# Moving the masks of the jobs, silu(0) with h(1), and z(0) to other places in three engine queues

## The chip, the cores and the metric

The kernel runs on one core of one Trainium2 chip. The metric is the device time of one execution, in microseconds; before the change the median of three runs is 196.71 us (196.63 to 196.82). TensorE multiplies matrices into PSUM; VectorE, ScalarE and GpSimd work element by element; SyncE only issues DMAs. Each engine works off its own queue in order, and they wait for one another by semaphores.

## The reference

2048 tokens of 512 elements are normalised; each goes to one of four experts by its token number, and an expert is one 512 x 512 context matrix W used three times. The result is added with a gate; then a second norm and a product with a weight quantised to fp8 follow, added with a second gate.

```python
h = layernorm(x)
for e in range(4):
    g = silu(h @ W[e].T);  u = h @ W[e].T
    y = (g * u) @ W[e]           # einsum('bsf,df->bsd', g * u, W[e])
    out = where(expert_ids == e, y, out)
x = x + tanh(g_xattn) * out
h2 = layernorm(x)
x = x + tanh(g_ffn) * scaled_mm(quant_e4m3(h2), quant_e4m3(weight))
```

## The kernel before, in words

The tokens are sorted by expert first, so that 16 tiles of 128 sorted tokens are gathered by GpSimd (`gather`, L342). A tile that holds tokens of two experts is worked on twice: there are 19 jobs, a job being one tile with one expert. Which tile and expert a job has is known only at run time (`job_e`, L824 to L829).

**Experts.** To keep precision with 16-bit operands, W is split into a high part `w_hi` and a low part `w_lo`, in four chunks k of 128 rows each. The split wants a scale per expert: ScalarE squares the chunks (`squares`, L616), TensorE sums them (`row_norms`, L426), VectorE makes the scale bits from that (`w_scaling`, L799: `row_sq` L802, `half_i`, `half_f`, `w_bits` L810), ScalarE writes `w_hi` (`w_high`, L623), VectorE `w_lo` (`w_low`, L854). Expert 0 and 1 are prepared ahead of the jobs, expert 2 in job 1, expert 3 in job 2.

**Norm of a tile i.** VectorE takes statistics (`stats_first` L865, `var_first` L871 and L873), GpSimd raises to the power -1/2 (`rstd_first` L352), VectorE makes the shift (`shift_first` L881), ScalarE writes h (`norm_first` L640). In GpSimd's queue the three first rstd stand between the 16 gathers, behind the gathers 4, 7 and 11 (L405 to L409).

**Job j.** TensorE transposes h (`transpose_h`, L449), ScalarE copies the high part (`hT_high` L614), VectorE writes the low part (`hT_low` L886); TensorE multiplies three products (`up`: L458, L462 and L466 for the first four jobs); ScalarE takes silu (`silu` L654), and z = silu(a) * a is made by VectorE in job 0 (`z_of` L894). In jobs 1 to 3 GpSimd makes it (L373) from `sg` and a copy `az` that ScalarE writes behind silu (L656). TensorE transposes z (L504), ScalarE and VectorE split it (`zT_high` L665, `zT_low` L899), TensorE multiplies by W again (`down`), and VectorE adds the product times `job_mul` to the tile (`add_y` L907).

**Tables of the jobs.** The factors of a job are tables over all 19 jobs: `job_inv_a` and `job_z_mul` (`product_tables`, L841) for the first product, and `job_mul` (`result_table`, L847) for the result. For `job_mul` the masks are needed (`masks`, L957): whether a slot of the tile belongs to the job's expert, times tanh of the gate, times the choice of expert (seven instructions, L960 to L969), and at its end the tables of the experts 0 and 1.

**Order.** All three queues are written out by hand. On ScalarE ahead of the jobs: w_high(0), the squares of expert 1, norm_first(0), hT_high(0), norm_first(1), w_high(1) in full; then job 0: silu(0), hT_high(1), two chunks of squares(2), zT_high(0), norm_first(2), the other two chunks. On VectorE ahead of the jobs (L1027 to L1043): w_low(0) chunk by chunk among the statistics of tiles 0 and 1, shift_first(0), hT_low(0), shift_first(1), w_scaling(1), product_tables(1), statistics of tile 2, and three chunks of w_low(1); then job 0: z_of(0), hT_low(1), the last chunk of w_low(1), shift_first(2), masks(), zT_low(0).

Of the kernel before, what the change touches and what calls it, by code (L numbers as in the profile page):

```python
# [43 lines left out]
def gated_experts_kernel(nc, x, ids, ctx_t, g_x, g_f, wf_t, out):  # L44
    T, D = x.shape
    E = ctx_t.shape[0]
    K = D // P
# [7 lines left out]
    with ExitStack() as stack:  # L55
# [173 lines left out]
        def w_scale(e, n):  # L229
            return w_bits[:, e, n:n + 1].bitcast(F32)  # L230
# [5 lines left out]
        def block_of(t, i):  # L236
            return t[:, bass.ds(i * D, D)]

        def w_block(t, e, k):
            return t[:, bass.ds(e * (K * D) + k * D, D)]  # L240
# [364 lines left out]
        def _(act):  # L605
# [6 lines left out]
            def hT_high(i):  # L612
                act.wait_ge(hT_done, i + 1)
                act.activation(block_of(hT_hi, i), hT_ps[:, :], ACT.Copy).then_inc(hT_hi_done, 1)  # L614

            def squares(e, chunks=range(K)):  # L616

                act.wait_ge(w_loaded[e], 16)
                for k in chunks:
                    act.activation(w_block(w_lo, e, k).bitcast(BF16), w_block(w32, e, k), ACT.Square)\  # L620
                        .then_inc(squares_done, 1)

            def w_high(e):  # L623
                act.wait_ge(w_scales, e + 1)
                for k in range(K):
                    act.activation(w_block(w_hi, e, k), w_block(w32, e, k), ACT.Copy, scale=w_scale(e, S_W))\  # L626
                        .then_inc(w_hi_done, 1)

# [14 lines left out]
            def norm_second(i):  # L643
                act.wait_ge(nmr2_done, i + 1)
                act.activation(block_of(h2, i), block_of(x1, i), ACT.Identity, bias=nmr2[:, :], scale=rstd2[:, :])\  # L645
                    .then_inc(h2_done, 1)

            def silu(j):
                act.wait_ge(a_done, j + 1)
                if isinstance(j, int) and j < E:  # L650
                    act.wait_ge(job_scales, 2 * (j + 1))
                if not isinstance(j, int) or j > 0:
                    act.wait_ge(z_done, j)
                act.activation(sg[:, :], a_ps[:, :], ACT.Silu, scale=job_inv_a[:, bass.ds(j, 1)]).then_inc(silu_done, 1)  # L654
                if z_on_pool(j):
                    act.activation(az[:, :], a_ps[:, :], ACT.Copy, scale=job_z_mul[:, bass.ds(j, 1)])\  # L656
                        .then_inc(az_done, 1)
# [9 lines left out]
            def job(j):  # L667
                fixed = isinstance(j, int)
                if not fixed or j < JOBS:
                    silu(j)  # L670
                if j + 1 < BY_DMA:
                    hT_high(j + 1)
                if fixed and j == 0:
                    squares(2, range(2))
                if fixed and 1 <= j and j + 1 < E:
                    w_high(j + 1)
                if not fixed or j > E:
                    norm_second(j - E - 1)
                if not fixed or j < JOBS:
                    zT_high(j)  # L680
                for i in [2] if j == 0 else first_in(j):
                    norm_first(i)
                if fixed and j == 0:
                    squares(2, range(2, K))
                if fixed and j == 1:
                    squares(3)
                if fixed and WF_SCALED <= j < WF_SCALED + K:
                    wf_scaling(j - WF_SCALED)
# [19 lines left out]
            squares(1, range(1, K))  # L708
            hT_high(0)
            norm_first(1)  # L710
            w_high(1)
            for j in range(TILES + E + 1):
                job(j)
                if j == E:
# [38 lines left out]
        def _(dve):  # L753
# [93 lines left out]
            def result_table(e):  # L847
                if e > 0:
                    dve.wait_ge(job_factors, e)
                add_expert(job_mul, job_of, e, INV_Y).then_inc(job_factors, 1)  # L850
# [3 lines left out]
            def w_low(e, chunks=range(K)):  # L854
                for k in chunks:
                    dve.wait_ge(w_hi_done, K * e + k + 1)
                    dve.scalar_tensor_tensor(out=w_block(w_lo, e, k), in0=w_block(w32, e, k), scalar=w_scale(e, S_W),  # L857
                                             in1=w_block(w_hi, e, k), op0=ALU.mult, op1=ALU.subtract)\
                        .then_inc(w_lo_done, 1)
# [16 lines left out]
            def shift_first(i):  # L876

                dve.wait_ge(rstd1_done, i + 1)
                if not isinstance(i, int) or i > 0:
                    dve.wait_ge(h_done, i)  # L880
                dve.scalar_tensor_tensor(out=nmr1[:, :], in0=mv1[:, 0:1], scalar=-1.0, in1=rstd1[:, :],  # L881
                                         op0=ALU.mult, op1=ALU.mult).then_inc(nmr1_done, 1)
# [74 lines left out]
            def masks():  # L957


                routed(dve.scalar_tensor_tensor(out=job_slot[:, :], in0=job_e[:, :], scalar=-float(P),  # L960
                                                in1=iota_slot[:, :], op0=ALU.mult, op1=ALU.add))
                routed(dve.tensor_scalar(slot_e[:, :], job_slot[:, :], start[:, 1:2], None, ALU.is_ge))
                for e in range(2, E):
                    routed(dve.scalar_tensor_tensor(out=slot_e[:, :], in0=job_slot[:, :], scalar=start[:, e:e + 1],
                                                    in1=slot_e[:, :], op0=ALU.is_ge, op1=ALU.add))
                routed(dve.tensor_tensor(mask[:, :], slot_e[:, :], job_e[:, :], ALU.is_equal))
                dve.wait_ge(tanh_done, 1)
                routed(dve.tensor_scalar(mask[:, :], mask[:, :], tg[:, 0:1], None, ALU.mult))
                routed(dve.tensor_tensor(job_of[:, :, :], job_is[:, :, :],  # L969
                                         mask[:, :].unsqueeze(1).to_broadcast([P, E, JOBS]), ALU.mult))  # L970
                result_table(0)
                result_table(1)

            def job(j):


                fixed = isinstance(j, int)
                new = first_in(j)
                if new:
                    stats_first(new[0])  # L980
                if fixed and j == TILES + E:
                    for n, op in enumerate([ALU.max, ALU.min]):
                        dve.tensor_reduce(ends[:, n:n + 1], block_of(x1, TILES - 1), AX.X, op).then_inc(rmax_done, 1)
                if E < j and j != JOBS:
                    shift_second(j - E - 1)
                if new:
                    var_first(new[0])
                if fixed and j < JOBS and not z_on_pool(j):
                    z_of(j)
                if fixed and 1 <= j and j + 1 < E:  # L990
                    w_scaling(j + 1)
                    w_low(j + 1, [0])
                if E + 1 < j and j != JOBS:
                    max_second(j - E - 2)
                if j == JOBS - 1:
                    max_second(j - E - 1)
                if j + 1 < BY_DMA:
                    hT_low(j + 1)
                if fixed and j == 0:
                    w_low(1, [3])  # L1000
                    shift_first(2)
                    masks()
                if fixed and 1 <= j and j + 1 < E:
                    shift_first(j + 2)
                    w_low(j + 1, range(1, K))
                    product_tables(j + 1)
                    result_table(j + 1)
                if not fixed or 1 <= j <= JOBS:
                    add_y(j - 1)
                if j == JOBS - 1:  # L1010
                    zT_low(j)
                if j == JOBS:
                    shift_second(j - E - 1)
                if E - 1 <= j and new:
                    shift_first(new[0])
                if not fixed or E <= j < TILES + E:
                    stats_second(j - E)
                if j < JOBS - 1:
                    zT_low(j)
                if not fixed or E <= j < TILES + E:  # L1020
                    var_second(j - E)
                for i in new[1:]:
                    stats_first(i)
                    var_first(i)
                    shift_first(i)
# [2 lines left out]
            stats_first(0)  # L1028
            var_first(0)
            w_low(0, [1])  # L1030
            shift_first(0)
            w_low(0, [2])
            stats_first(1)
# [6 lines left out]
            stats_first(2)  # L1040
            w_low(1, [0])
            var_first(2)
            w_low(1, [1, 2])  # L1043
            for j in range(TILES + E + 1):
                job(j)
                if WF_MAX <= j < WF_MAX + 2:
# [87 lines left out]
```

## Time and profile before

| | before |
|---|---|
| median of three runs | 196.71 us |
| the profiled execution | 196.66 us |
| its span, first to last instruction | 194.8 us |
| busy TensorE / VectorE / ScalarE / GpSimd | 156.2 / 151.0 / 112.0 / 83.0 us |
| mean granted TensorE clock | 0.977 |

The span is one profiled execution, and all times below count from its start. Busy time says little about the end, as the stages have different limits: the set-up and the first jobs take some 50 us, the jobs last to about 148 us, the quantised product follows, and GpSimd scatters the result at the end. "idle before <-releaser" behind a row is how long the engine stood still ahead of it and which instruction ended that.

### The profile page before, as it was taken

Reading aid. Unit: us, or ns where it says so; the run is one execution under the profiler, and the core shown is the slowest. Engines: PE = TensorE matmul, PEld = TensorE weight load, DVE = VectorE, ACT = ScalarE, POOL = GpSimd, SP = SyncE. Lnnn points to the kernel's source line nnn. Section 1 sums busy time; section 2 is a strip of 40 time slices with the busy share of each in tenths; the row PEclk is TensorE's granted clock in tenths of the full one; section 3 lists DMA queues with packets and bytes.
Section 4 is the critical chain, followed back from the end, with each engine's and each line's share of the span. In section 5 each row is a group of like instructions: output and inputs, shape, how many; then the busy total and the mean of one; then the engine's idle time right before and its main releaser. Section 6 shows DMA issues by size and latency. Waiting matters only on the chain.

```text
span 194.8 us, 3253 instructions
## 1 busy us (share of the span) xinstructions
PE 156.2 (80%) x822; PEld 80.3 (41%) x828; DVE 151.0 (77%) x346; ACT 112.0 (57%) x166; POOL 83.0 (43%) x117
## 2 busy tenths in 40 slices
PE   0151969799999799899999899999978799999300
PEld 0110435244555344444444445545433487765000
DVE  2876799898766799899998888677686698999600
ACT  3256698597342855767797644334322698977500
POOL 8258887512311443224456685111102003588770
PEclk9999999999999999999999999999999999999955
DMA  0937998400000221122211211000000001133351
GB/s 3 359 125 191 377 400 273 113 2 0 0 3 0 56 54 30 27 54 57 54 29 40 44 27 27 3 0 0 2 5 0 0 0 57 54 162 162 162 217 54
DMA packets 15440, 15.68 MB, mean 80 GB/s; under 512 B 10816, under 2 KB 11328, under 8 KB 15424
## 3 DMA queue, kind: packets, MB, share of 16 engines
q1 hardware_dynamic: 12576, 7.09, 12.1%
q0 software_dynamic: 2560, 8.39, 12.0%
q8 instruction: 8, 0.13, 0.3%
q14 instruction: 8, 0.07, 0.1%
q10 hardware_dynamic: 288, 0.00, 0.1%
HBM read 8.92 MB, written 4.19 MB: 67 GB/s over the span
## 4 chain that ended last, share of the span: by engine, by line
PE 35%; DVE 29%; issue 14%; POOL 12%; ACT 5%; DMA 1%; DVEq 1%; POOLq 0%
PE four_ps L466 9%; PE four_ps L458 9%; PE four_ps L475 9%; POOL out L365 6%; POOL x L342 3%; DVE zT_lo L899 3%; PE four_ps L504 3%; DVE bn L865 3%; DVE bn L913 2%; DVE w_lo L857 2%; PE q_ps L578 2%; DVE x L907 2%; DVE z L894 1%; DMA ids_s<-in_ids 1%; POOL rstd L352 1%
## 5 line engine op out<-in xcount | busy, mean ns | idle before, releaser
L360 POOL TENSOR_TENSOR rstd<-var,minus_half 128x1 f32<-128x1 f32 x16 | 8.8, 550 | 49.8 <-DVE var L921 49.8
L365 POOL DMA_INDIRECT out<-x,token_of x16 | 20.1, 1255 | 19.9 <-DVE x L1090 15.9
L458 PE MATMUL four_ps<-w_hi,hT_hi 128*128 x76 | 21.4, 393 | 1.4 <-ACT w_hi L626 1.3
L665 ACT ACTIVATE zT_hi<-four_ps 128x512 f16<-128x512 f32 x19 | 11.3, 595 | 18.2 <-PE four_ps L504 18.2
L654 ACT ACTIVATE sg<-four_ps,job_inv_a 128x512 f32<-128x512 f32 x19 | 12.9, 679 | 13.7 <-PE four_ps L475 12.5
L342 POOL DMA_INDIRECT x<-in_x,token_of x16 | 17.4, 1091 | 7.1 <-issue 4.2
L458 PE MATMUL four_ps<-w_hi,zT_hi 128*128 x76 | 19.5, 379 | 1.1 <-DVE x L907 1.1
L645 ACT ACTIVATE w<-x,nmr,rstd 128x512 f32<-128x512 f32 x16 | 13.0, 810 | 12.8 <-DVE nmr L927 12.4
L466 PE MATMUL four_ps<-w_lo,hT_hi 128*128 x76 | 19.7, 381 | 0.0
L475 PE MATMUL four_ps<-w_hi,zT_lo 128*128 x76 | 19.5, 379 | 0.0
L466 PE MATMUL four_ps<-w_lo,zT_hi 128*128 x76 | 19.5, 379 | 0.0
L907 DVE SCALAR_TENSOR_TENSOR x<-four_ps,job_mul,x 128x512 f32 x19 | 14.2, 746 | 6.2 <-PE four_ps L475 6.1
L504 PE MATMUL four_ps<-ident,z 128*128 128x128 f32 x76 | 12.1, 281 | 5.2 <-DVE z L894 4.9
L599 PE MATMUL four_ps<-wf_q,qT 128*128 128x512 bf16 x60 | 15.1, 379 | 0.8 <-ACT qT L727 0.6
L475 PE MATMUL four_ps<-w_hi,hT_lo 128*128 x60 | 15.4, 379 | 0.0
L640 ACT ACTIVATE h<-x,nmr,rstd 128x512 f32<-128x512 f32 x16 | 12.9, 804 | 3.5 <-DVE nmr L881 3.5
L894 DVE SCALAR_TENSOR_TENSOR z<-four_ps,job_z_mul,sg 128x512 f32<-128x512 f32 x16 | 12.0, 749 | 3.4 <-ACT sg L654 3.4
L352 POOL TENSOR_TENSOR rstd<-var,minus_half 128x1 f32<-128x1 f32 x16 | 8.9, 556 | 12.7 <-DVE var L873 12.6
L899 DVE TENSOR_TENSOR zT_lo<-four_ps,zT_hi 128x512 f16<-128x512 f32 x19 | 13.1, 690 | 0.6
L626 ACT ACTIVATE w_hi<-w,w_bits 128x512 f16<-128x512 f32 x16 | 10.2, 711 | 5.8 <-DVE w_bits L810 5.8
L504 PEld LDWEIGHTS four_ps<-ident,z 128*128 128x128 f32 x76 | 8.5, 140 | 11.7 <-DVE z L894 9.1
L857 DVE SCALAR_TENSOR_TENSOR w_lo<-w,w_bits,w_hi 128x512 f16<-128x512 f32 x16 | 11.6, 750 | 1.8 <-ACT w_hi L626 1.7
(146 smaller groups left out, 316.7 us busy)
## 6 DMA issues: line engine op xcount, KB each, us to landing
w<-in_ctx_t SPq DMA_DIRECT2D x4, 1024.0 KB, 9.4
wf<-in_wf_t SPq DMA_DIRECT2D x1, 512.0 KB, 15.1
x<-in_x,token_of POOLq DMA_INDIRECT x16, 5.7
out<-x,token_of POOLq DMA_INDIRECT x16, 2.9
hT_hi<-h_row SPq DMA_TRANSPOSE x9, 2.3
hT_lo<-h_row SPq DMA_TRANSPOSE x9, 2.3
ids_s<-in_ids SPq DMA_DIRECT2D x1, 8.0 KB, 2.9
g_s<-in_g_x ACTq DMA_DIRECT2D x1, 0.5 KB, 2.7
```

The source lines that it names most:

```text
L342: pool.indirect_dma_start(block_of(x1, i), None, x, bass.IndirectOffsetOnAxis(ap=token_of[:, i:i + 1], axis=0), bounds_check=T - 1).then_i ...
L365: pool.indirect_dma_start(out, bass.IndirectOffsetOnAxis(ap=token_of[:, i:i + 1], axis=0), block_of(x1, i), None, bounds_check=T - 1).then ...
L458: pe.matmul(ps, lhs_hi(k), w_block(w_hi, expert, k), start=(k == 0), stop=False)
L466: mm = pe.matmul(ps, lhs_hi(k), w_block(w_lo, expert, k), start=False, stop=(first is not None and k == K - 1))
L475: mm = pe.matmul(ps, lhs_lo(k), w_block(w_hi, expert, k), start=False, stop=(k == K - 1))
L504: mm = pe.transpose(zT_ps[:, k * P:(k + 1) * P], z[:, k * P:(k + 1) * P], ident[:, :])
L599: mm = pe.matmul(four_ps[:, i % 4 * D:(i % 4 + 1) * D], qT[:, i % NF, k * P:(k + 1) * P], wf_q[:, k * D:(k + 1) * D], start=(k == 0), stop ...
L645: act.activation(block_of(h2, i), block_of(x1, i), ACT.Identity, bias=nmr2[:, :], scale=rstd2[:, :])\
L857: dve.scalar_tensor_tensor(out=w_block(w_lo, e, k), in0=w_block(w32, e, k), scalar=w_scale(e, S_W), in1=w_block(w_hi, e, k), op0=ALU.mult, ...
L894: dve.scalar_tensor_tensor(out=z[:, :], in0=a_ps[:, :], scalar=job_z_mul[:, j:j + 1], in1=sg[:, :], op0=ALU.mult, op1=ALU.mult).then_inc(z ...
L899: dve.tensor_tensor(zT_lo[:, :], zT_ps[:, :], zT_hi[:, :], ALU.subtract).then_inc(zT_lo_done, 1)
L907: dve.scalar_tensor_tensor(out=block_of(x1, tile), in0=y_ps[:, :], scalar=job_mul[:, bass.ds(j, 1)], in1=block_of(x1, tile), op0=ALU.mult, ...
```

## The change

Nothing is computed differently; three things are moved in the queues of ScalarE and VectorE. GpSimd, TensorE and SyncE have the same programs as before.

1. `masks()` loses the two result tables at its end, and its seven instructions go ahead of `shift_first(0)` on VectorE. The two result tables stay in job 0, where the masks were.
2. On ScalarE `w_high(1)` is split: two chunks ahead of job 0, the other two behind silu(0) and hT_high(1).
3. On VectorE the chunks 1 and 2 of `w_low(1)` move from ahead of job 0 to behind z_of(0) and hT_low(1), where chunk 3 was.

```diff
-            def w_high(e):
+            def w_high(e, chunks=range(K)):
                 act.wait_ge(w_scales, e + 1)
-                for k in range(K):
+                for k in chunks:
...
-                if fixed and j == 0:
+                if j == 0:
+                    w_high(1, range(2, K))
                     squares(2, range(2))
...
             norm_first(1)
-            w_high(1)
+            w_high(1, range(2))
...
                 routed(dve.tensor_tensor(job_of[:, :, :], job_is[:, :, :],
                                          mask[:, :].unsqueeze(1).to_broadcast([P, E, JOBS]), ALU.mult))
-                result_table(0)
-                result_table(1)
...
-                if fixed and j == 0:
-                    w_low(1, [3])
+                if j == 0:
+                    w_low(1, range(1, K))
                     shift_first(2)
-                    masks()
+                    result_table(0)
+                    result_table(1)
...
             w_low(0, [1])
+            masks()
             shift_first(0)
...
             w_low(1, [0])
             var_first(2)
-            w_low(1, [1, 2])
```

## Rows read from the trace of the kernel before

**Rows 1.** The page: busy time, share of the span and instructions by engine

```profile
PE 156.2 (80%) x822; PEld 80.3 (41%) x828; DVE 151.0 (77%) x346; ACT 112.0 (57%) x166; POOL 83.0 (43%) x117
```

**Rows 2.** The chain of waits, 8 to 52 us: start, length, engine and line

```profile
35.00 1.12 DVE w_bits L810
```

**Rows 3.** Timeline of VectorE: start, length, instruction, [idle before <-releaser]

```profile
16.33 0.74 DVE L857 SCALAR_TENSOR_TENSOR w_lo<-w,w_bits,w_hi 128x512 f16<-128x512 f32 x1
...
18.60 0.16 DVE L881 SCALAR_TENSOR_TENSOR nmr<-mv,rstd 128x1 f32<-128x1 f32 x1 [1.53 <-POOL rstd L352]
...
23.08 0.16 DVE L881 SCALAR_TENSOR_TENSOR nmr<-mv,rstd 128x1 f32<-128x1 f32 x1 [0.71 <-POOL rstd L352]
...
24.25 0.22 DVE L810 SCALAR_TENSOR_TENSOR w_bits<-scale_coef,half_f,scale_off 128x4 int32<-128x4 f32 x1
...
27.85 0.74 DVE L894 SCALAR_TENSOR_TENSOR z<-four_ps,job_z_mul,sg 128x512 f32<-128x512 f32 x1
...
29.11 0.74 DVE L857 SCALAR_TENSOR_TENSOR w_lo<-w,w_bits,w_hi 128x512 f16<-128x512 f32 x1
29.77 0.16 DVE L881 SCALAR_TENSOR_TENSOR nmr<-mv,rstd 128x1 f32<-128x1 f32 x1
29.85 0.17 DVE L960 SCALAR_TENSOR_TENSOR job_slot<-job_e,iota_slot 128x19 f32<-128x19 f32 x1
...
31.63 0.48 DVE L837 TENSOR_SCALAR job_mul<-job_of,w_bits 128x19 f32<-128x19 f32 x1
...
32.30 0.68 DVE L899 TENSOR_TENSOR zT_lo<-four_ps,zT_hi 128x512 f16<-128x512 f32 x1
...
33.91 0.68 DVE L802 TENSOR_REDUCE row_sq<-q_ps 128x1 f32<-128x512 f32 x1
...
36.97 0.75 DVE L857 SCALAR_TENSOR_TENSOR w_lo<-w,w_bits,w_hi 128x512 f16<-128x512 f32 x1 [0.86 <-ACT w_hi L626]
...
44.10 0.43 DVE L810 SCALAR_TENSOR_TENSOR w_bits<-scale_coef,half_f,scale_off 128x4 int32<-128x4 f32 x1
```

**Rows 4.** Timeline of ScalarE, columns as above

```profile
24.51 2.56 ACT L626 ACTIVATE w_hi<-w,w_bits 128x512 f16<-128x512 f32 x4 [0.42 <-DVE w_bits L810]
26.98 0.67 ACT L654 ACTIVATE sg<-four_ps,job_inv_a 128x512 f32<-128x512 f32 x1
...
29.96 0.81 ACT L640 ACTIVATE h<-x,nmr,rstd 128x512 f32<-128x512 f32 x1
30.68 1.14 ACT L620 ACTIVATE w_lo<-w 128x512 bf16<-128x512 f32 x2
...
33.09 0.60 ACT L614 ACTIVATE hT_hi<-four_ps 128x512 f16<-128x512 f32 x1
36.15 2.56 ACT L626 ACTIVATE w_hi<-w,w_bits 128x512 f16<-128x512 f32 x4 [2.46 <-DVE w_bits L810]
...
39.09 0.80 ACT L640 ACTIVATE h<-x,nmr,rstd 128x512 f32<-128x512 f32 x1
```

**Rows 5.** Timeline of GpSimd, columns as above

```profile
17.98 0.59 POOL L352 TENSOR_TENSOR rstd<-var,minus_half 128x1 f32<-128x1 f32 x1
...
28.85 0.57 POOL L352 TENSOR_TENSOR rstd<-var,minus_half 128x1 f32<-128x1 f32 x1
...
33.77 1.02 POOL L342 DMA_INDIRECT x<-in_x,token_of  x1 [0.30 <-issue]
34.80 1.28 POOL L373 TENSOR_TENSOR z<-az,sg 128x512 f32<-128x512 f32 x1
...
43.24 1.26 POOL L373 TENSOR_TENSOR z<-az,sg 128x512 f32<-128x512 f32 x1 [6.64 <-ACT az L656]
```

**Rows 6.** Timeline of TensorE, columns as above

```profile
23.56 1.91 PE L462 MATMUL four_ps<-w_hi,hT_lo 128*128 x4
25.27 1.18 PE L466 MATMUL four_ps<-w_lo,hT_hi 128*128 x4
...
32.39 0.81 PE L431 MATMUL q_ps<-w_lo,ones_bf 128*128 128x512 bf16 x3
```

## Prediction

> **What bounds the kernel now.** I read the page first: no engine is busy throughout, TensorE least idle with 80% [rows 1], so the sum has to come from the stage that the change touches, the set-up of jobs 0 to 3 (16 to 50 us). There the chain of waits shows which engine ends last: from the shift at 23.08 us [rows 3] it lies on VectorE, almost without a gap, until w_bits of expert 2 at 35.00, which takes 1.12 us [rows 2]; ScalarE sits idle for 2.46 us until that result and starts w_high(2) at 36.15 [rows 4]. Then the timelines, engine by engine. VectorE's shows two things. First, ahead of tile 0's shift it is idle for 1.53 us, and ahead of tile 1's for 0.71 us, both ended by GpSimd's rstd; these shifts don't come sooner if VectorE does less [rows 3]. Second, w_bits, which takes 0.22 us where nothing disturbs it, took 1.12 at 35.00 and 0.43 at 44.10 [rows 2, 3]; GpSimd's z ran from 34.80 to 36.08 and from 43.24 to 44.50 [rows 5], and both times w_bits ended within 0.04 us of z's end. So w_scaling(2) on VectorE stands behind z(1) on GpSimd, and z(1) began when the last gather (33.77 + 1.02 [rows 5]) left GpSimd's queue, with its operands there since the end of az (before 33.2, where hT_high(2) follows [rows 4]). What decides is therefore whether w_bits(2) comes before 34.80 or after.
>
> **Masks ahead of shift_first(0).** From the first of the seven instructions at 29.85 to the first result table at 31.63 they take 1.78 us [rows 3]; the tables stay in job 0. Moved behind w_lo(0, 1), which ends at 16.33 + 0.74 = 17.07, with the start 0.08 before that end as successive VectorE instructions have it (nmr at 29.77 with 0.16, next at 29.85), they fill 16.99 to 18.77; the shift was at 18.60 [rows 3]. So 1.53 of the 1.78 is hidden by the wait for rstd(0), and the shift is 0.17 us late. Waiting behind it: norm_first(0) on ScalarE, transpose_h(0) and up(0) on TensorE. The added wait inside the masks (tanh) is for work that ScalarE does ahead of w_high(0), so it is over. On VectorE itself the 0.17 vanishes in the 0.71 us ahead of the next shift, which waits for GpSimd's queue. Unknown is whether the masks and rstd(0) (17.98, 0.59 us [rows 5]) hold each other up: from the nearest row, w_lo at 29.11 beside rstd(2) at 28.85 took its usual 0.74 [rows 3, 5], so I take nothing; the other end is the whole 0.59. Less than 0.17 isn't possible unless the seven run faster.
> Here a rule of the Trainium skill speaks against the change: "SBUF — State Buffer", section "Who interferes with whom", says that a VectorE instruction with two SBUF inputs and a GpSimd instruction that reads SBUF exclude each other, and that the later one waits out the earlier one. The trace agrees for w_bits beside z (1.12 for 0.22), not for w_lo beside rstd (0.74). By the rule the masks' two-input instructions would meet rstd(0), and the sum would lose up to the 0.59 above.
>
> **silu(0) and h(1) inside w_high(1).** up(0) ends at 25.27 + 1.18 = 26.45 [rows 6], now 26.62. ScalarE runs two of the four w_hi chunks from 24.51 (some half of the 2.56 [rows 4]) to 25.8, then waits 0.8 us; the queue behind it (h(1)'s copy, the other two chunks, squares(2), zT_high(0), norm_first(2)) waits along. silu(0) starts some 0.04 behind up(0) (a semaphore's way: rstd(0) ends at 18.57, the shift starts at 18.60), at 26.66 instead of 26.98 [rows 4], and is done at 27.33. So z(0) runs at 27.35 instead of 27.85: 0.50 early [rows 3]. That alone is worth nothing, as z(1) on GpSimd is pinned to 34.80 by the gathers. Bounds of up(0): its matmuls came at 0.43 us each (four in 1.91) and only in the last group faster [rows 6]; if the last four stay at the slow pace, up(0) ends another 4 x 0.21 = 0.85 later, if the pace rises when it did, the 0.17 shrinks to some 0.1. I take 0.17, the plain shift.
>
> **z(0) ahead of w_low(1, 1 to 3).** VectorE waits for silu(0) until 27.35. Then z and hT_low(1) take 29.11 - 27.85 = 1.26, three w_lo 3 x 0.66 (29.11 to 29.77) [rows 3]: the w_lo's start at 28.61, the last ends at 30.67, and shift_first(2) is at 30.59, 0.82 later than before. up(1) wants the last w_lo only in its third group of matmuls, near 31.0: covered. Who waits: norm_first(2), 30.79 instead of 29.96, and behind it the last two squares(2), done 0.72 + 1.14 later at 32.65 instead of 31.82 [rows 4]. TensorE's last norm matmul (some 0.38: three in 0.81 [rows 6] at a pitch of 0.22) ends at 33.05. VectorE meanwhile goes from the shift through the two tables (0.5 to 0.7: 31.63 to 32.30) and 1.61 us (32.30 to 33.91) more [rows 3]: free at 32.7 to 32.9. So row_sq(2) is at 33.09, ended by the norms, 0.82 earlier than 33.91; w_bits follows 35.00 - 33.91 = 1.09 later, at 34.18, done at 34.41. It is ahead of z(1) by 0.62, so it isn't held.
>
> **What is late next.** ScalarE's silu(1), az and hT_high(2) end at most 1.87 behind squares(2) (33.09 + 0.60 - 31.82 [rows 4]), at 34.5; w_high(2) starts there instead of 36.15 and ends at 37.1 instead of 38.7. w_lo(2, 0) could start at 35.2, but has two SBUF inputs, as w_bits has, and z(1) is running. If held, it starts between 35.9 (w_bits' end less its own 0.22) and 36.1, against 36.97: 0.87 to 1.07 early, I take 1.0. If not held, shift_first(3) is next, at the end of rstd(3) behind z(1), 34.80 + 1.28 + 0.57 = 36.6, against 36.97 + 0.66 + 0.60 = 38.2: 1.6 early. TensorE's transposes of z(1) stay behind its end at 36.08, and up(2) then finds all w_hi there. From w_lo(2, 0) to w_bits(3) VectorE is busy without a gap, so w_bits(3) comes at 43.1. norm_first(3) starts at 37.4 instead of 39.09 [rows 4], which brings squares(3), silu(2) and z(2) forward by 1.67: z(2) runs 41.57 to 42.83 [rows 5] and is out of the way of w_bits(3), which takes 0.22 instead of 0.43. w_hi(3) starts 1.0 + 0.2 = 1.2 us earlier, and up(3) and all after it hang on that; nothing behind (gathers end by 34.8) is tied to a fixed time, so the later stages shift as they are.
> Sum: 196.66 (the profiled execution; span 194.8, 1.86 around it, 0.05 below the median 196.71) - 1.2 = 195.46. On the median, **195.5 us**. Own range: 194.9 to 196.1, where the low end has w_lo not held and the high end z(1) starting 0.6 earlier with w_bits(2) stuck behind it (its end then moves with it, so 0.6 is left).
>
> **Rivals.**
> Bigger gain: w_lo(2, 0) isn't held by z(1). For it: w_lo beside rstd(2) wasn't. Against it: both w_bits. VectorE is 1.6 early, w_bits(3) lands inside z(2) and ends with it near 42.83 against 44.53: 1.7 in all, 195.0 us. Chance 0.12.
> No change: w_bits(2) is late by over 0.62 and falls behind z(1) once more, ends at 36.1 as before, and nothing behind it moves: 196.7 us, give or take 0.2. It needs two of the bounds above together, or up(0) at its slow pace alone (0.85). Against it: the idle times that absorb them. This is also the case that the change doesn't do what it says: earlier z(0), same end. Chance 0.18.
> Slower: the three w_lo's, now back to back from 28.61, shut out GpSimd's rstd(2), due at 28.85, to their end at 30.67. It is then 1.8 late, and so are the gathers behind it and z(1), at 36.6 and done by 37.9; rstd(3) ends at 38.4 and so shift_first(3) is at 38.4 against 38.2: 0.2 slower. It decides from 1.6 us of delay in GpSimd's queue. If the masks delay rstd(0) by up to 0.59 too, the loss is 0.8: 196.9 to 197.5, middle 197.2 us. Against it: in the rows neither hurt the other (29.11 beside 28.85), though there rstd began before w_lo. Chance 0.11. The rule of the Trainium skill named above ("SBUF — State Buffer", "Who interferes with whom") gives just this result if w_lo holds the port first.
>
> **How the numbers follow.** Forecast 0.59, bigger gain 0.12, no change 0.18, slower 0.11. The likeliest gives 195.5. The range has to take in the bigger gain and no change: 194.8 to 196.9, leaving out the slower case and some edges. About 0.2% (0.39 us) is what a measurement of this kernel can tell from no change: faster 0.59 + 0.12 = 0.71, same 0.18, slower 0.11.
>
> **What would show it.** Right, step by step: masks between 17.0 and 18.8 with the shift at 18.8; silu(0) near 26.7 with ScalarE idle ahead of it; z(0) near 27.35; shift_first(2) near 30.6; w_bits(2) of 0.22 us, ended before z(1) starts; w_lo(2, 0) long, ended with z(1); w_bits(3) of 0.22; w_hi(3) near 43.35 against 44.56. Wrong: w_bits(2) of over a microsecond again (no change), rstd(2) starting at 30.7 or z(1) past 35.5 (slower), up(0) still running at 27.0 (the chain too late), or an early stage that gains 1.2 while the jobs after 50 us give it back.

## The result and the profile after

The changed kernel takes **195.47 us** (median of 20 executions), the kernel before 196.63 us (20 executions): 1.16 us less. The ratio of the means is 0.996, 95% interval 0.9943 to 0.9977, which is 0.74 us. The medians lie further apart than the means because the times of the changed kernel fall into groups: 13 of the 20 at 195.31 to 195.75, two at 196.2, one at 196.73, and four at 197.36 to 197.52, which is slower than the kernel before.

Two executions are read below. One took 195.39 us (span 193.5, experiment 5) and, by its time, stands for the commonest group; the other took 196.22 us (span 194.5). They tell more together than either alone.

The timeline of VectorE in the execution of 195.39 us, as in [rows 3] (line numbers of VectorE are one higher than before); start, length, instruction, [idle before <-releaser]:

```profile
18.47 0.24 DVE L970 TENSOR_TENSOR job_of<-job_is,mask 128x76 f32<-128x76 f32 x1
18.75 0.16 DVE L882 SCALAR_TENSOR_TENSOR nmr<-mv,rstd 128x1 f32<-128x1 f32 x1
...
26.49 0.74 DVE L895 SCALAR_TENSOR_TENSOR z<-four_ps,job_z_mul,sg 128x512 f32<-128x512 f32 x1
...
27.74 2.07 DVE L858 SCALAR_TENSOR_TENSOR w_lo<-w,w_bits,w_hi 128x512 f16<-128x512 f32 x3
...
32.41 0.69 DVE L803 TENSOR_REDUCE row_sq<-q_ps 128x1 f32<-128x512 f32 x1 [0.44 <-PE q_ps L431]
...
33.51 0.22 DVE L811 SCALAR_TENSOR_TENSOR w_bits<-scale_coef,half_f,scale_off 128x4 int32<-128x4 f32 x1
34.59 2.07 DVE L858 SCALAR_TENSOR_TENSOR w_lo<-w,w_bits,w_hi 128x512 f16<-128x512 f32 x1 [0.86 <-ACT w_hi L626]
...
37.18 0.14 DVE L882 SCALAR_TENSOR_TENSOR nmr<-mv,rstd 128x1 f32<-128x1 f32 x1
...
43.03 0.22 DVE L811 SCALAR_TENSOR_TENSOR w_bits<-scale_coef,half_f,scale_off 128x4 int32<-128x4 f32 x1
```

GpSimd in the same execution, as in [rows 5]:

```profile
28.52 1.05 POOL L352 TENSOR_TENSOR rstd<-var,minus_half 128x1 f32<-128x1 f32 x1
...
33.77 1.02 POOL L342 DMA_INDIRECT x<-in_x,token_of  x1 [0.30 <-issue]
34.81 1.28 POOL L373 TENSOR_TENSOR z<-az,sg 128x512 f32<-128x512 f32 x1
...
41.52 1.27 POOL L373 TENSOR_TENSOR z<-az,sg 128x512 f32<-128x512 f32 x1 [4.45 <-ACT az L656]
```

ScalarE in the same execution, as in [rows 4]:

```profile
25.71 0.67 ACT L654 ACTIVATE sg<-four_ps,job_inv_a 128x512 f32<-128x512 f32 x1
...
33.76 2.56 ACT L626 ACTIVATE w_hi<-w,w_bits 128x512 f16<-128x512 f32 x4 [0.30 <-DVE w_bits L811]
...
43.28 2.56 ACT L626 ACTIVATE w_hi<-w,w_bits 128x512 f16<-128x512 f32 x4 [0.98 <-DVE w_bits L811]
```

TensorE in the same execution, up(0) as in [rows 6] and, at 48.34, the first transpose behind up(3):

```profile
21.99 1.43 PE L458 MATMUL four_ps<-w_hi,hT_hi 128*128 x4
...
24.12 1.03 PE L466 MATMUL four_ps<-w_lo,hT_hi 128*128 x4
...
48.34 0.65 PE L449 MATMUL four_ps<-ident,h 128*128 128x128 f32 x4 [0.21 <-issue]
```

The reader is to see four things. w_bits(2) takes 0.22 us at 33.51, not 1.12 [rows 2], and ends 1.08 us ahead of z(1). The wait has a new owner: w_lo(2, 0), 0.74 us where nothing disturbs it, takes 2.07 and ends at 36.66, 0.57 behind the end of z(1) (34.81 + 1.28 = 36.09): it has waited z(1) out and then done its own work. From there VectorE is ahead by about a microsecond: the shift of tile 3 is at 37.18, where the prediction had 38.2 for the kernel before, and w_high(3) is 1.28 us early (44.56 - 43.28). And that is the whole gain: the transpose at 48.34 is 1.28 earlier than its row in the trace of the kernel before,

```profile
49.62 0.65 PE L449 MATMUL four_ps<-ident,h 128*128 128x128 f32 x4 [0.21 <-issue]
```

and the span is 1.3 shorter (194.8 - 193.5). Nothing is given back later.

The same rows in the execution of 196.22 us. TensorE, then VectorE, then GpSimd:

```profile
22.07 1.91 PE L458 MATMUL four_ps<-w_hi,hT_hi 128*128 x4
...
25.48 1.28 PE L466 MATMUL four_ps<-w_lo,hT_hi 128*128 x4
...
49.27 0.65 PE L449 MATMUL four_ps<-ident,h 128*128 128x128 f32 x4 [0.21 <-issue]
```

```profile
27.52 0.75 DVE L895 SCALAR_TENSOR_TENSOR z<-four_ps,job_z_mul,sg 128x512 f32<-128x512 f32 x1 [0.85 <-ACT sg L654]
...
34.52 1.25 DVE L811 SCALAR_TENSOR_TENSOR w_bits<-scale_coef,half_f,scale_off 128x4 int32<-128x4 f32 x1
```

```profile
28.63 0.58 POOL L352 TENSOR_TENSOR rstd<-var,minus_half 128x1 f32<-128x1 f32 x1
...
34.46 1.28 POOL L373 TENSOR_TENSOR z<-az,sg 128x512 f32<-128x512 f32 x1
```

Here the matmuls of up(0) keep the pace of 0.43 us (1.91 for four) until the third group; up(0) ends at 25.48 + 1.28 = 26.76, where the other execution had 24.12 + 1.03 = 25.15. z(0) is 1.03 later, w_bits(2) 1.01 later, and it is held as before. What is left of the gain, 49.62 - 49.27 = 0.35, is z(1) starting 0.34 earlier than in [rows 5].

### The profile page after: what moved, and what is told of

The parts are those of the page before. It is cut to its first block, busy times and chain, and to the rows that moved or that the text cites. A ratio compares the mean times of both kernels' runs of the same rounds, so it can differ in the third digit from the quotient of the medians.

```text
span 194.5 us, 3260 instructions
## 1 busy us (share of the span) xinstructions
PE 156.6 (81%) x828; PEld 80.3 (41%) x828; DVE 151.0 (78%) x346; ACT 111.9 (58%) x166; POOL 82.7 (43%) x117
## 4 chain that ended last, share of the span: by engine, by line
PE 40%; DVE 26%; issue 11%; POOL 8%; ACT 6%; DMA 4%; DVEq 1%; SPq 0%; POOLq 0%
PE four_ps L458 10%; PE four_ps L466 10%; PE four_ps L475 9%; POOL out L365 6%; DMA w<-in_ctx_t 4%; PE four_ps L504 3%; DVE bn L914 2%; DVE zT_lo L900 2%; DVE bn L866 2%; PE q_ps L431 2%; DVE w_lo L858 2%; PE q_ps L578 2%; DVE z L895 2%; PE four_ps L449 1%; DVE x L908 1%
```

## The experiments

Two questions had to be told apart. First, is it the meeting of w_bits(2) with z(1) that decides, and from which distance? Second, which part of the change moves w_bits(2): the masks, the order around silu(0) and z(0), or both? The kernels ran in three groups, each beside the kernel before, whose medians there were 196.76, 196.80 and 196.72 us.

**1. The masks alone**: the kernel before, with the masks moved and nothing else.

```diff
+            masks()
             shift_first(0)
...
                     shift_first(2)
-                    masks()
+                    result_table(0)
+                    result_table(1)
```

> The kernel before with the masks alone moved ahead of tile 0's shift (the two result tables stay in job 0); silu(0), w_high(1), z(0) and w_low(1) as before. Theory: the gain is a race between w_bits(2) on VectorE and z(1) on GpSimd, and the masks alone bring w_bits forward: VectorE is then free near 32.0 us and row_sq(2) waits for the norm matmuls (near 33.3), so w_bits(2) starts near 34.4, with z(1) near 34.5 to 34.8. Time 195.4 where w_bits is first, 196.2 where it is not: median under 196.0. Rival (the earlier z(0) is what pays, and the masks on VectorE were hidden): 196.6, as before.

Measured: 196.81 us, ratio 1.0001 (0.9988 to 1.0013). VectorE, then z(1) from GpSimd's timeline:

```profile
33.21 0.69 DVE L802 TENSOR_REDUCE row_sq<-q_ps 128x1 f32<-128x512 f32 x1 [1.28 <-PE q_ps L431]
...
34.31 1.78 DVE L810 SCALAR_TENSOR_TENSOR w_bits<-scale_coef,half_f,scale_off 128x4 int32<-128x4 f32 x1
...
34.79 1.27 POOL L373 TENSOR_TENSOR z<-az,sg 128x512 f32<-128x512 f32 x1
```

VectorE got its time back, as expected: it waits 1.28 us for the norms. But the expected gain did not come: w_bits(2) starts 0.48 us **ahead** of z(1)'s row, would need 0.22, and ends with z(1) all the same. This was the first sign that the boundary is not at z(1)'s row.

**2. The order alone**: the changed kernel with the masks back in job 0.

```diff
             w_low(0, [1])
-            masks()
             shift_first(0)
...
                     shift_first(2)
+                    masks()
                     result_table(0)
```

> The changed kernel with the masks put back into job 0, between shift_first(2) and the two result tables; w_high(1) split around silu(0), z(0) ahead of three chunks of w_low(1). Theory: VectorE reaches row_sq(2) some 1.8 us later than in the changed kernel, near 34.7, and w_bits(2) near 35.8, behind the start of z(1); it ends with z(1) or just after, at 35.8 to 36.1: 196.3 to 196.8. Rival (z(0) half a microsecond earlier is worth that much by itself): 196.1 or less.

Measured: 196.76 us, ratio 1.0005 (0.9993 to 1.0017).

```profile
35.70 0.57 DVE L811 SCALAR_TENSOR_TENSOR w_bits<-scale_coef,half_f,scale_off 128x4 int32<-128x4 f32 x1
...
34.97 1.27 POOL L373 TENSOR_TENSOR z<-az,sg 128x512 f32<-128x512 f32 x1
```

As expected: z(0) is early (27.29), the masks fill what that gave, and w_bits(2) waits out the end of z(1). Neither part alone gains anything that these runs can tell from nothing.

**3. z(1) later**: the changed kernel, with a memset (128 x 512, 0.54 us) on GpSimd ahead of z(1).

```diff
             def job(j):
+                if j == 1:
+                    pool.memset(spare[:, :], 0.0)
                 if z_on_pool(j):
```

> The changed kernel with one fill of 128x512 (some 0.5 us, nothing reads it) on GpSimd just ahead of z(1). Theory of the race: z(1) then starts near 34.9, w_bits(2) (34.5) always is first and takes 0.22 us, although z(1) itself is later; w_lo(2, 0) is held by z(1) in its place: 195.4 to 195.8 in every execution, none in a group at 196.2. Rival (the spread of the changed kernel's times has nothing to do with this pair): the same spread, and the median later by up to 0.5 us.

Measured: 195.83 us (six of seven executions at 195.72 to 196.0), ratio 0.9949 (0.9933 to 0.9965). The profiled execution is the seventh, of 197.86 us. Its VectorE and GpSimd:

```profile
34.43 1.82 DVE L814 SCALAR_TENSOR_TENSOR w_bits<-scale_coef,half_f,scale_off 128x4 int32<-128x4 f32 x1
...
34.46 0.54 POOL L378 MEMSET spare<- 128x512 f32 x1
34.95 1.27 POOL L374 TENSOR_TENSOR z<-az,sg 128x512 f32<-128x512 f32 x1
```

w_bits(2) again starts first, 0.52 us ahead, and again is held to z(1)'s end. As the memset starts with it, this run alone can't say which of GpSimd's two instructions held it. The other six have no trace; their 0.4 us above the changed kernel's 195.39 is what a z(1) that much later should cost w_lo(2, 0), if it is held.

**4. w_bits with one input**: the changed kernel, with the one instruction of w_bits, which reads three tables, written as four that each read one.

```diff
-                dve.scalar_tensor_tensor(out=w_bits[:, e, :], in0=scale_coef[:, :], scalar=half_f[:, e:e + 1],
-                                         in1=scale_off[:, :], op0=ALU.mult, op1=ALU.add).then_inc(w_scales, 1)
+                for n, (coef, off) in enumerate(SCALES):
+                    ins = dve.tensor_scalar(w_bits[:, e, n:n + 1], half_f[:, e:e + 1], float(coef), float(off * ONE),
+                                            ALU.mult, ALU.add)
+                ins.then_inc(w_scales, 1)
```

> The changed kernel with w_bits written by four VectorE instructions with one input from memory each (the four constants are immediates) in place of one instruction with two inputs. Theory: what holds w_bits beside z(1) is its second input, so these are not held wherever they fall: w_bits(2) takes 0.2 to 0.4 us and ends near 34.9 although z(1) runs, w_bits(3) likewise; then w_hi(2) starts near 34.9: 195.3 to 195.6 in every execution. Rival (any VectorE instruction, or any small one, is held by z): w_bits(2) ends with z(1) near 35.7 and the time is 196.2.

Measured: 195.56 us (195.13 to 195.66), ratio 0.9932 (0.9915 to 0.9949). w_bits(2) takes 0.34 us at 33.67, w_lo(2, 0) is held for 1.95. No more than the changed kernel's commonest group has, as it must be if that group's w_bits(2) is free already.

**5. The changed kernel once more**, for its trace (above) and its place beside the runs of this group.

> The changed kernel as it is, for a second trace. Theory (two groups of executions): TensorE's matmuls of up(0) go over from 0.43 to 0.22 us each at a point that differs between executions, and silu(0), which now stands right behind up(0), follows it. Where up(0) ends near 25.9 us, z(0) comes at 26.6 and w_bits(2) starts at 33.7, over a microsecond ahead of z(1), takes 0.22 us, and the time is 195.4; where it ends after 26.4, z(0) comes after 27.2, w_bits(2) after 34.3 and ends with z(1) near 35.8: 196.2. The trace shows one of these pairs whole. Rival (the groups come from a later stage): up(0)'s end and the time don't go together.

Measured: 195.39 us (195.35 to 195.73, and one of 196.6), ratio 0.9941 (0.9921 to 0.9962).

**6. w_bits with one input in the kernel before**: the diff of experiment 4, nothing moved.

> The kernel before with nothing moved, only w_bits written by four VectorE instructions with one input from memory each. Theory: w_bits(2) starts at 35.0 as before but ends at 35.35 instead of 36.11, w_hi(2) starts at 35.4; w_lo(2, 0) is held by z(1) to 36.1 instead of starting at 36.97; w_bits(3) isn't held either: 195.7 to 196.0 without any move. Rival (the hold is hidden by other work): 196.7.

Measured: 196.1 us, ratio 0.997 (0.9953 to 0.9988); one of the twelve executions took 578.02 us, has no trace and stays unexplained. Of the other eleven, seven took 195.76 to 196.21 us and four 196.71 to 197.09, as long as the kernel before; none of the four was traced. VectorE, then z(1), in an execution of 196.21 us:

```profile
35.17 0.34 DVE L811 TENSOR_SCALAR w_bits<-half_f 128x1 int32<-128x1 f32 x4
...
34.99 1.28 POOL L373 TENSOR_TENSOR z<-az,sg 128x512 f32<-128x512 f32 x1
```

With the place unchanged, w_bits(2) now runs in the middle of z(1) in 0.34 us, as w_bits(3) does beside z(2). The form of the instruction has changed along with its inputs, but a row of experiment 5 tells these apart: hT_low, which has two tensor inputs like w_bits, but one of them in PSUM, where all that w_bits reads lies in SBUF (the buffers made by `sb` in the kernel), runs at 50.13 inside z(3) (49.56 to 50.83) and takes its usual 0.68 us. So it is the second input from SBUF, not the work on VectorE, that made 1.12 of 0.22. On the medians the hold by itself costs the kernel before 0.7 us (196.8 - 196.1).

**7. A busy TensorE**: the changed kernel, with 14 matmuls ahead of up(0), whose results nobody reads.

```diff
+            busy(10)
             row_norms(1, 0)
+            busy(4)
             transpose_h(0)
```

> The changed kernel with 14 matmuls of 128x512 that nothing reads on TensorE ahead of up(0), in time in which it waits (10 ahead of the first norm matmul of expert 1, 4 behind it). Theory: TensorE is then at its fast pace for all of up(0), which ends near 24.7 us instead of 25.9 to 26.8; silu(0) follows the two chunks of w_hi at 25.9, z(0) at 26.6, w_bits(2) at 33.7: every execution is in the fast group, 195.3 to 195.5, none at 196.2. Rival: up(0) keeps its slow matmuls, or the times still fall into the same groups.

Measured: 196.02 us, ratio 0.9959 (0.9937 to 0.9981): six of twelve executions at 195.21 to 195.45, six at 196.59 to 196.66. The profiled one (195.45) has up(0) at the faster pace throughout:

```profile
22.05 1.03 PE L458 MATMUL four_ps<-w_hi,hT_hi 128*128 x4 [0.22 <-ACT hT_hi L620]
```

up(0) ends at 24.81, yet silu(0) is at 25.80 (25.71 in experiment 5): it then stands behind the two w_hi chunks instead. So the pace of up(0) is worth nothing below the 25.15 of the commonest group. What the other half of the executions lose 1.3 us by, no trace shows; experiment 10 has a candidate.

**8. silu(0) back**: the changed kernel with w_high(1) whole ahead of silu(0), as before.

```diff
                 if j == 0:
-                    w_high(1, range(2, K))
                     squares(2, range(2))
...
-            w_high(1, range(2))
+            w_high(1)
```

> The changed kernel with ScalarE's part undone: w_high(1) in full ahead of silu(0), while the masks stay moved and z(0) still stands ahead of three chunks of w_low(1). Theory: silu(0) is at 27.0 and z(0) at 27.85 in every execution, w_bits(2) follows near 34.8 and is held by z(1) every time: 196.1 to 196.7, no execution near 195.4. Rival (the masks and z(0) carry the gain, silu(0) is a detail): 195.4 to 195.8.

Measured: 196.42 us (196.26 to 196.97), ratio 0.9981 (0.9969 to 0.9993).

```profile
27.79 0.75 DVE L894 SCALAR_TENSOR_TENSOR z<-four_ps,job_z_mul,sg 128x512 f32<-128x512 f32 x1 [1.07 <-ACT sg L654]
...
34.79 1.25 DVE L810 SCALAR_TENSOR_TENSOR w_bits<-scale_coef,half_f,scale_off 128x4 int32<-128x4 f32 x1
```

up(0) had the faster pace early here (it ends at 25.52), but silu(0) stands behind w_hi until 27.09. z(0) is 1.3 us later than in experiment 5, and so is w_bits(2), which is held. The traced execution is one of the two slowest (196.96 us); none of the eleven came near 195.4.

**9. The masks alone, w_bits with one input**: experiment 1 with the diff of experiment 4.

> The kernel before with the masks alone moved, and w_bits written by four VectorE instructions with one input from memory each; silu(0), w_high(1), z(0) and w_low(1) stay as before. Theory: the reorder around silu(0) and z(0) is of use only because it takes w_bits(2) out of the reach of z(1); where w_bits can't be held, the masks alone do it: w_bits(2) ends near 34.7, w_lo(2, 0) is held by z(1) to about 36.1 as in the changed kernel: 195.3 to 195.7. Rival (the earlier z(0) has a worth of its own): 196.0 or more.

Measured: 195.5 us (195.47 to 195.81), ratio 0.994 (0.9927 to 0.9953).

```profile
27.90 0.74 DVE L896 SCALAR_TENSOR_TENSOR z<-four_ps,job_z_mul,sg 128x512 f32<-128x512 f32 x1
...
34.38 0.34 DVE L811 TENSOR_SCALAR w_bits<-half_f 128x1 int32<-128x1 f32 x4
35.58 1.13 DVE L859 SCALAR_TENSOR_TENSOR w_lo<-w,w_bits,w_hi 128x512 f16<-128x512 f32 x1 [0.86 <-ACT w_hi L626]
```

The masks alone, worth nothing in experiment 1, are worth the whole 1.2 us once w_bits(2) can't be held. z(0) is as late as before, and up(0) was slow in this execution. The order around silu(0) and z(0) is then not needed at all; in the changed kernel its only use is to carry w_bits(2) out of z(1)'s reach.

**10 and 11. w_bits(2) at chosen places**: experiment 7 with a reduction ahead of w_bits(2), over 256 columns in the first and 512 in the second; its result isn't used.

```diff
+                if e == 2:
+                    dve.tensor_reduce(spare[:, :], x1[:, 0:512], AX.X, ALU.max)
                 dve.scalar_tensor_tensor(out=w_bits[:, e, :], ...
```

> The changed kernel with the 14 idle-time matmuls on TensorE (so that up(0) ends early every time) and one reduction of 128x256 on VectorE just ahead of w_bits(2), whose result nothing reads; w_bits(2) then starts near 33.9 instead of 33.6, some 0.95 us ahead of the row of z(1) and just behind the start of the last gather. Theory (GpSimd holds the port for z from the moment that z is next in its queue, which is while the last gather runs): w_bits(2) is held to about 36.1 and takes 2.2 us; span near 194.8. Rival of the prediction (the one that starts first goes first): w_bits takes 0.22 us, span near 193.5 to 193.7.

> As the run with 128x256, with a reduction of 128x512: w_bits(2) near 34.2, some 0.65 us ahead of the row of z(1), the place that the prediction gave it. Theory: held to about 36.1, 1.9 us long, span near 194.8. Rival of the prediction: 0.22 us, span near 193.6 to 193.9.

Measured: 196.91 us with 256 columns, ratio 0.9997 (0.9983 to 1.0011), one of eight executions at 195.65, the others at 196.8 to 197.1. With 512 columns 196.91 us, all eight within 0.03, ratio 1.0011 (1.0001 to 1.0021). The second one's VectorE and GpSimd:

```profile
33.50 0.69 DVE L819 TENSOR_REDUCE spare<-x 128x1 f32<-128x512 f32 x1
34.10 2.01 DVE L820 SCALAR_TENSOR_TENSOR w_bits<-scale_coef,half_f,scale_off 128x4 int32<-128x4 f32 x1
...
33.76 1.02 POOL L343 DMA_INDIRECT x<-in_x,token_of  x1 [0.30 <-issue]
34.80 1.28 POOL L374 TENSOR_TENSOR z<-az,sg 128x512 f32<-128x512 f32 x1
```

This settles the boundary for the forecast: w_bits(2) at 34.10, 0.70 us ahead of z(1)'s row, takes 2.01 us. It isn't the gather beside it that holds it. In the same trace w_bits(0), the same instruction, stands as far inside a gather; behind that one comes another gather (14.25) instead of z(1), and it takes 0.22 us:

```profile
13.30 0.22 DVE L820 SCALAR_TENSOR_TENSOR w_bits<-scale_coef,half_f,scale_off 128x4 int32<-128x4 f32 x1
...
12.93 1.01 POOL L343 DMA_INDIRECT x<-in_x,token_of  x1 [0.31 <-issue]
```

The run with 256 columns gives no answer to its own question, where the boundary lies between a start 0.70 us ahead (held) and one 1.30 us ahead (free, 33.51 against 34.81). In its profiled execution up(1) came at the slow pace, so w_bits(2) was at 35.10, inside z(1); the one execution of 195.65 us, which a free w_bits(2) would fit, has no trace. TensorE's timeline there, and the row of 28 to 31 us by stretches (start:end, length, busy us and count of PE, PEld, DVE, ACT and POOL, granted clock, DMA share, GB/s):

```profile
27.39 0.75 PE L505 MATMUL four_ps<-ident,z 128*128 128x128 f32 x4 [2.12 <-DVE z L904]
27.94 1.91 PE L459 MATMUL four_ps<-w_hi,hT_hi 128*128 x4
```

```profile
28.00:31.00 3.00, 3.00 (x9) 1.04 (x8) 2.96 (x8) 2.63 (x6) 2.71 (x3) 0.50 1.04 377
```

TensorE had finished up(0) early and stood still for 2.12 us ahead of the transposes; then the granted clock was 0.50, its lower level of 1.2 GHz, and four matmuls took 1.91 us instead of 1.03. The wait alone doesn't bring this: in the trace of the run with 512 columns TensorE stood still for 2.23 us at the same place, and up(1) followed at 1.03 us for four; so it did behind 2.13, 2.24, 2.41 and 2.64 us in the traces of experiments 7, 1, 6 and 8. What else it takes stays open. That the slower half of experiment 7 is the same is likely (its clock over the whole span is 0.964 to 0.967, as here), but no trace shows it.

**12. z(1) on VectorE**: the changed kernel, with z of job 1 made as in job 0.

```diff
-            return 0 < j < E
+            return 1 < j < E
```

> The changed kernel with z(1) made by VectorE as z(0) is, so that GpSimd makes z(2) and z(3) only. Theory: nothing large then stands on GpSimd beside w_bits(2) and w_lo(2); w_bits(2) takes 0.22 us near 34.2, w_lo(2, 0) 0.75 us near 35.2 instead of ending at 36.66, shift_first(3) moves from 37.2 to about 36.5, and TensorE transposes z(1) near 34.9 instead of 36.15: 0.4 to 0.7 us under the changed kernel's 195.4, so 194.7 to 195.0, and no execution is held. Rival (VectorE's 0.67 us for z(1) costs what the hold cost): 195.3 to 195.7.

Measured: 195.54 us (195.25 to 196.05), ratio 0.9944 (0.993 to 0.9957).

```profile
32.63 0.75 DVE L895 SCALAR_TENSOR_TENSOR z<-four_ps,job_z_mul,sg 128x512 f32<-128x512 f32 x1 [0.38 <-ACT sg L654]
...
35.48 0.75 DVE L858 SCALAR_TENSOR_TENSOR w_lo<-w,w_bits,w_hi 128x512 f16<-128x512 f32 x1 [0.86 <-ACT w_hi L626]
...
42.60 0.43 DVE L811 SCALAR_TENSOR_TENSOR w_bits<-scale_coef,half_f,scale_off 128x4 int32<-128x4 f32 x1
```

With z(1) off GpSimd, w_lo(2, 0) takes 0.75 us, which confirms what held it. But the expected further gain did not come: z(1) itself costs VectorE 0.75, w_bits(3) now meets z(2) (41.75 + 1.26) and takes 0.43, and the transpose behind up(3) is at 48.12 against 48.34. Of the 1.3 us that w_lo(2, 0) no longer waits, 0.2 is left. No version here beats the changed kernel clearly; those of experiments 4 and 9 match its commonest group, and none of the eleven executions they had was above 195.81.

## Why the prediction was right in its sum, and where it was wrong

| step | predicted | in 195.39 us | in 196.22 us |
|---|---|---|---|
| shift of tile 0 | 18.77 | 18.75 | 18.76 |
| up(0) ends | 26.62 | 25.15 | 26.76 |
| silu(0) / z(0) | 26.66 / 27.35 | 25.71 / 26.49 | 26.80 / 27.52 |
| shift of tile 2 | 30.59 | 29.73 | 30.77 |
| row_sq(2) | 33.09 | 32.41 | 33.42 |
| w_bits(2), length | 34.18, 0.22 | 33.51, 0.22 | 34.52, 1.25 |
| z(1) | 34.80 | 34.81 | 34.46 |
| w_bits(3), length | 43.1, 0.22 | 43.03, 0.22 | 43.75, 0.43 |
| w_high(3) | 43.35 | 43.28 | 44.22 |

**What bounds the kernel** was right. Experiment 6 shows it directly: w_bits(2) beside z(1) costs because of its second input from SBUF. **The masks** were right: the shift is 0.15 us late, 0.17 was forecast, and rstd(0), for which the prediction's other end was up to 0.59 us more, took 0.59 and 0.65 us in the two executions, 0.59 before.

**The step that failed is "It is ahead of z(1) by 0.62, so it isn't held."** The prediction took the start of z(1)'s row as the boundary. Experiments 1, 3 and 11 have w_bits(2) 0.48, 0.52 and 0.70 us ahead of that row, and all three are held to z(1)'s end; so is w_lo(2, 0) in experiment 5, 0.22 us ahead. The only free w_bits(2) with its two inputs seen start 1.30 (experiment 5) and 1.31 us (experiment 7: 33.58, with z(1) at 34.89) ahead. At the forecast place of 34.18 the kernel would have gained nothing: experiment 11 has nearly that place (34.10), and takes 196.91 us. In all three of the held ones w_bits(2) starts within the row of the last gather, behind which z(1) or the memset follows within 0.03 us; the two free ones end ahead of that gather (33.73 against 33.77 in experiment 5). A gather by itself holds no such instruction: in experiment 5 the three w_lo's from 27.74 keep their pace beside the gather of 27.49 to 28.50, and w_bits(0) in experiment 11 is free beside one. So what comes behind the gather decides. That GpSimd claims what w_bits(2) needs for z(1) while the last gather still runs would fit; no run shows that claim by itself, and experiment 10, which was to narrow the distance down, didn't. The Trainium skill, "SBUF — State Buffer", section "Who interferes with whom", has it that "Issue order, not op shape, decides who blocks." Taken by the starts in the profile, that would leave w_bits(2) free in experiment 11 (34.10 against 34.80, with 0.22 to do); measured were 2.01 us. The measurement decides: by the starts in the profile that order doesn't hold here, and whether z(1) was issued ahead of its row, no run shows.

**The second miss made up for the first: the pace of up(0).** The prediction carried over the 26.45 of the one trace it had, and on the earlier side allowed only for its 0.17 to shrink to some 0.1. But the point at which the matmuls go from 0.43 to 0.22 us differs between executions of one kernel: up(0) ended at 25.15 and at 26.76. Before the change this was hidden, since silu(0) stood behind all of w_high(1) until 26.98 [rows 4]; experiment 8 shows that with an up(0) that ended at 25.52. Now silu(0) follows up(0), z(0) comes at 26.49 in the commonest case, and w_bits(2) at 33.51, out of reach. Where the pace rises late, as in the execution of 196.22 us, it is held again, and only 0.35 us is left. That the sum came out so near was therefore luck: a pace that the prediction didn't foresee put w_bits(2) 0.67 us ahead of its forecast place, and just that took it past a boundary that the prediction had wrong. So the prediction's "That alone is worth nothing" on the early z(0) is true only of z(0) alone (experiment 2); with the masks gone, it is what the gain hangs on.

**What is late next** was right in its size. That w_lo(2, 0) is held by z(1) was forecast at 0.87 to 1.07 us early; the shift behind it is 1.0 early (38.2 - 37.18). This is also why w_bits(2) at 33.51 is worth no more than it would have been at 34.18, had it been free there: both end in the same wait, for z(1). w_bits(3) clear of z(2) with 0.22 us, and w_high(3) 1.28 early where 1.2 was forecast, came as the prediction had them.

**The rivals.** "No change" happens in the changed kernel itself, in the execution of 196.22 us, where up(0) is slow: the mechanism that this rival named, except that 0.35 us stays, as z(1) starts at 34.46. It asked for w_bits(2) to be over 0.62 us late; 0.34 was enough (34.52 against 34.18). (Its 0.85 for up(0) at the slow pace is too much by its own rows, 1.91 - 1.18 = 0.73.) "Bigger gain" fell: w_lo(2, 0) is held (2.07, 1.95 and 1.13 us in experiments 5, 4 and 9, 0.75 in experiment 12). "Slower" was seen in small: beside the three w_lo's back to back, which start 0.78 us ahead of it, rstd(2) takes 1.05 us in experiment 5 instead of 0.57. That delays GpSimd by 0.5 us, not the 1.8 of that rival, and it isn't certain: in experiments 3 and 12 the w_lo's start first as well (by 0.02 and 0.61 us), and rstd(2) takes 0.57 and 0.58. z(1) stays at 34.8 only because gathers ahead of it are shorter than before; in the execution of 196.22 us, where rstd(2) starts first and takes 0.58, it is at 34.46.

## What to carry to other kernels

A tiny instruction with two inputs from SBUF is worth as much attention as a large one when another engine's work can hold it: written with one input, it wasn't caught (experiments 6 and 9), whereas moving it works only if it clears the other's work by more than the profile's starts suggest. Try the parts of a change alone and together, since here each was worth nothing and both were worth 1.2 us. And look at more than one execution: a forecast from one trace takes a length that varies, like that of up(0), for a constant.

## What the runs showed of the hardware

An instruction on VectorE with two inputs from SBUF was held by GpSimd's z when it started up to 0.70 us before z's row, while GpSimd's row was still a gather (experiment 11, 2.01 us for 0.22). Beside a gather with another gather behind it, the same instruction took 0.22 us.

The pace of a group of matmuls can differ between executions of the same program: 1.43 us and 1.91 us for the first four of up(0) after the same work. The granted clock doesn't tell the two apart: it reads 1.00 from 20 to 26 us in both traces.

In two traces TensorE's granted clock fell to its lower level after TensorE had waited; why there and not elsewhere stays open. Experiment 10 shows 0.50 behind a wait of 2.12 us, where five other traces have 1.03 us for four matmuls behind 2.13 to 2.64 us. In experiment 3's execution of 197.86 us TensorE had waited chunk by chunk for the late w_high(2) up to 39 us; then the clock read 0.57 on the mean of four microseconds (columns as above), and eight matmuls of up(2) took nearly double the 1.03 us for four that they have in the kernel before, behind the same kind of waits (39.10):

```profile
39.00:43.00 4.00, 3.98 (x11) 1.60 (x12) 3.96 (x10) 3.27 (x7) 0.00 (x0) 0.57 0.01 2
```

```profile
39.24 1.86 PE L465 MATMUL four_ps<-w_hi,hT_lo 128*128 x4
40.89 1.91 PE L469 MATMUL four_ps<-w_lo,hT_hi 128*128 x4
```

The changed kernel's four executions near 197.4 us have the same clock over the whole span (0.965 or 0.966), as has the kernel before in its rare ones of 197.5; that they lose their time in the same way is likely, but none of them was traced.
